# Batch 1's attention mask: loaded and converted row tile by row tile inside heads 2 to 9

## The edit

Batch 0's mask is loaded and converted in the prologue as before, but its conversions stand in two blocks of four behind the first two groups. Batch 1's mask is no longer loaded there. In heads 2 to 9 SyncE loads one row tile of it (128 KB) into the single buffer mask_late, after the head's bias tile 0, and ScalarE converts it at the end of the head. SyncE waits before each such load until the tile of the head before is converted.

```diff
-MASKS_BESIDE = -(-B * S // P // (B * NG - 1))
+MASKS_BEHIND = (0, 4, 8, 8, 8)
+LATE_MASKS = (2, 2 + T)
...
-        mask_u8 = [carve(T, S, dt=U8) for _ in range(B)]
+        mask_u8 = carve(T, S, dt=U8)
+        taken[0] += T * S // 4
...
+        mask_late = odd_parts[:, 0, 0, :].bitcast(U8)
...
             load_x(1)
-            load_mask(0)
+            sp.dma_start(mask_u8, a["mask"][0, :, :].rearrange("(t p) k -> p t k", p=P)).then_inc(mask_in, 16)
...
             store_x1(0)
-            load_mask(1)
...
-            def convert_mask(first, end):
-
-                for i in range(first, min(end, T * B)):
-                    if i % T == 0:
-                        act.wait_ge(mask_in[i // T], 16)
-                    act.activation(neg_mask[:, i // T, i % T, :], mask_u8[i // T][:, i % T, :], ACT.Copy,
-                                   scale=MASKED).then_inc(mask_done, 1)
+            def convert_mask(t):
+                act.wait_ge(mask_in, 16)
+                act.activation(neg_mask[:, 0, t, :], mask_u8[:, t, :], ACT.Copy, scale=MASKED).then_inc(mask_done, 1)
...
                     if n > 0:
                         second_part(k, n - 1)
-                    convert_mask(MASKS_BESIDE * k + n, MASKS_BESIDE * k + n + 1)
...
-                convert_mask(MASKS_BESIDE * k + QK, MASKS_BESIDE * (k + 1))
+                for t in range(MASKS_BEHIND[k], MASKS_BEHIND[k + 1]):
+                    convert_mask(t)
...
-            def head(u, parity, ahead=True, first=0):
+            def load_late_mask(u):
+
+                sp.wait_ge(mask_done, T + u - LATE_MASKS[0])
+                sp.dma_start(mask_late, a["mask"][B - 1, bass.ds((u - LATE_MASKS[0]) * P, P), :])\
+                  .then_inc(mask_late_in, 16)
+
+            def head(u, parity, ahead=True, first=0, late_mask=False):
                 for t in range(first, T):
+                    if t == 1 and late_mask:
+                        load_late_mask(u)
 
                     sp.wait_ge(pt_ready[1], T + T * u - T + t + 1)
                     load_bias(sp, u, t)
...
-            head_pairs(sp, 2, U - 2, head)
+            head_pairs(sp, *LATE_MASKS, lambda u, parity: head(u, parity, late_mask=True))
+            head_pairs(sp, LATE_MASKS[1], U - 2, head)
...
+            def convert_late_mask(u):
+                t = u - LATE_MASKS[0]
+                act.wait_ge(mask_late_in, 16 * t + 16)
+                act.activation(neg_mask[:, B - 1, bass.ds(t, 1), :].rearrange("p o k -> p (o k)"), mask_late,
+                               ACT.Copy, scale=MASKED).then_inc(mask_done, 1)
+
+            def head(u, parity, saves=True, ahead=True, late_mask=False):
...
+                    if t == T - 1 and late_mask:
+                        convert_late_mask(u)
...
-            head_pairs(act, 2, U - 2, head)
+            head_pairs(act, *LATE_MASKS, lambda u, parity: head(u, parity, late_mask=True))
+            head_pairs(act, LATE_MASKS[1], U - 2, head)
```

More of the change, by code:

```diff
@@ L189, in layer_kernel @@
         idle_set = sem("idle_set")
-        mask_in, mask_done = [sem(f"mask_in{b}") for b in range(B)], sem("mask_done")
+        mask_in, mask_late_in, mask_done = sem("mask_in"), sem("mask_late_in"), sem("mask_done")
         angle_ready, sin_ready, en_ready = sem("angle_ready"), sem("sin_ready"), sem("en_ready")
@@ L280, in load_x @@
                   .then_inc(x_in_ready[b], 16)
-            def load_mask(b):
-                sp.dma_start(mask_u8[b], a["mask"][b, :, :].rearrange("(t p) k -> p t k", p=P))\
-                  .then_inc(mask_in[b], 16)
             load_x(0)
@@ L781, in exponentials @@
                                bias=neg_max[:, parity, t:t + 1]).then_inc(probs_ready, 1)
-            def head(u, parity, saves=True, ahead=True):
+            def convert_late_mask(u):
[4 more added lines that the diff above has]
+            def head(u, parity, saves=True, ahead=True, late_mask=False):
                 for t in range(T):
```

## The program it belongs to

```python
emb = silu(sin_emb(timestep)) @ W_ada + b_ada
scale, shift = split(emb[:, None, :], 2, axis=-1)
x = ln(src) * (1.0 + scale) + shift
q, k, v = (heads(x @ W + b) for W, b in ((Wq, bq), (Wk, bk), (Wv, bv)))
scores = einsum('bhqd,bhkd->bhqk', q / sqrt(HEAD_DIM), k)
scores = scores + attention_bias
scores = where(src_mask, -inf, scores)
ctx = einsum('bhqk,bhkd->bhqd', softmax(scores), v)
x = x + (ctx @ Wo + bo)
h = ln(x) * g2 + beta2
return x + gelu2(h @ W1 + b1) @ W2 + b2
```

## Where the time went without the edit

| | |
|---|---|
| time, median of 3 | 705.39 us |
| profiled execution: its time, its span | 704.94 us, 703.1 us |
| busy: TensorE, VectorE, ScalarE, GpSimd | 674.9, 548.3, 576.9, 556.7 us |
| mask conversions (L372) | 16 x 1.051 us |
| mask additions (L699) | 224 x 2.148 us |
| DMA over the span | 172.58 MB, mean 245 GB/s |

### Profiler output for the unedited kernel

One profiled execution on the slowest core, in us unless ns is written; L12 is line 12 of the kernel. 1 busy time (PEld: TensorE's weight loads), 2 busy tenths in 40 slices (PEclk: granted clock), 3 DMA queues, 4 the chain that ended last, 5 costly groups with the idle time before them and its releaser, 6 DMA issues.

```text
span 703.1 us, 17491 instructions
## 1 busy us (share of the span) xinstructions
PE 674.9 (96%) x5670; PEld 470.6 (67%) x5670; DVE 548.3 (78%) x1007; ACT 576.9 (82%) x826; POOL 556.7 (79%) x288
## 2 busy tenths in 40 slices
PE   6978999999999999999999999999999998899997
PEld 2534656666666666666666666666666667689897
DVE  7985878888888888888888888888888876575431
ACT  3867889899889999899889999899889986877650
POOL 0428989999989999988999998899999945283590
PEclk9999999999999999999999999999999999999999
DMA  8995798998898999888988889988988850000001
GB/s 257 348 351 177 265 340 298 287 313 305 296 297 292 295 301 298 299 310 300 306 286 295 301 290 284 327 301 299 302 289 293 303 185 1 1 1 31 31 0 61
DMA packets 68876, 172.58 MB, mean 245 GB/s; under 512 B 9264, under 2 KB 26928, under 8 KB 68848
## 3 DMA queue, kind: packets, MB, share of 16 engines
q1 hardware_dynamic: 66976, 165.65, 70.8%
q10 hardware_dynamic: 1152, 4.19, 1.6%
q0 software_dynamic: 720, 2.37, 1.0%
HBM read 161.69 MB, written 10.49 MB: 245 GB/s over the span
## 4 chain that ended last, share of the span: by engine, by line
PE 64%; POOL 15%; DVE 7%; issue 6%; DMA 4%; ACT 3%; DVEq 0%; POOLq 0%; SPq 0%; ACTq 0%
PE banks L840 23%; POOL ring L699 12%; PE banks L829 12%; PE banks L853 11%; PE banks L1254 7%; PE banks L1240 5%; DVE big L756 3%; DMA x_dram<-x_b_o 2%; PE banks L826 2%; DVE ring L738 1%; POOL x_b_o L713 1%; PE banks L1217 1%; DMA ring<-in_bias 1%; PE banks L639 1%; POOL big L719 1%
## 5 line engine op out<-in xcount | busy, mean ns | idle before, releaser
L699 POOL TENSOR_TENSOR ring<-ring,neg_mask 128x1024 f32<-128x1024 f32 x224 | 472.4, 2148 | 31.7 <-DMA ring<-in_bias 31.7
L738 DVE CUSTOM_DVE_ANT_0 ring<-banks,ring 128x1024 f32<-128x1024 f32 x256 | 312.4, 1221 | 68.2 <-issue 54.6
L780 ACT ACTIVATE ring<-ring,neg_max 128x1024 f32<-128x1024 f32 x256 | 294.9, 1152 | 38.4 <-DVE neg_max L738 31.2
L840 PEld LDWEIGHTS banks<-ident,ring 128*128 128x128 f32 x2048 | 236.1, 140 | 66.2 <-DVE big L756 16.1
L840 PE MATMUL banks<-ident,ring 128*128 128x128 f32 x2048 | 268.4, 274 | 4.1 <-DVE big L756 1.4
L801 ACT ACTIVATE big<-banks 128x512 f32<-128x512 f32 x320 | 181.6, 588 | 11.5 <-PE banks L840 11.5
L829 PE MATMUL banks<-k_st,q_st 128*128 128x512 bf16 x512 | 153.3, 381 | 2.6 <-DVE big L525 1.9
L853 PE MATMUL banks<-big,v_st 128*32 128x256 f32 x2048 | 136.4, 385 | 0.0
L756 DVE COPY big<-banks 128x512 f32<-128x512 f32 x192 | 131.0, 682 | 2.1 <-PE banks L840 2.0
L853 PEld LDWEIGHTS banks<-big,v_st 128*32 128x32 f32 x2048 | 53.7, 109 | 43.5 <-issue 21.0
L829 PEld LDWEIGHTS banks<-k_st,q_st 128*128 128x128 bf16 x512 | 42.5, 98 | 50.6 <-DVE neg_max L738 30.5
(11 more groups left out here) (127 smaller groups left out, 550.6 us busy)
## 6 DMA issues: line engine op xcount, KB each, us to landing
ring<-in_bias SPq DMA_DIRECT2D x248, 512.0 KB, 4.8
q_st<-q_parts SPq DMA_DIRECT2D x64, 96.0 KB, 3.9
ring<-in_bias ACTq DMA_DIRECT2D x8, 512.0 KB, 6.8
k_st<-k_parts SPq DMA_DIRECT2D x64, 64.0 KB, 3.7
k_st<-k_parts SPq DMA_DIRECT2D x32, 96.0 KB, 3.6
ctx_all<-in_x SPq DMA_DIRECT2D x2, 1024.0 KB, 6.9
big<-in_mask SPq DMA_DIRECT2D x2, 1024.0 KB, 12.5
w<-in_W POOLq DMA_DIRECT2D x2, 1024.0 KB, 8.9
```

The source lines that it names most:

```text
L699: pool.tensor_tensor(ring[:, t, :], ring[:, t, :], neg_mask[:, bass.ds(u // H, 1), t, :].rearrange("p o k -> p (o k)"), ALU.add).then_inc( ...
L738: nc.vector.tensor_tensor_reduce(out=ring[:, t, :], in0=banks[:, s:s + 2, :].rearrange("p b n -> p (b n)"), in1=ring[:, t, :], scale=-1.0, ...
L780: act.activation(ring[:, t, :], ring[:, t, :], ACT.Exp, scale=-1.0, bias=neg_max[:, parity, t:t + 1]).then_inc(probs_ready, 1)
L840: last = nc.tensor.transpose(banks[:, pt_bank(half, t), k * P:(k + 1) * P], ring[:, t, kt * P:(kt + 1) * P], ident[:, :])
```

## A guess before measuring

It took late bias loads, then GpSimd's seven additions and a serial tail, to set the pace: 23.8 us a head in place of 15.8 for seven heads. 705.4 + 53 - 5 = 753 us, 8 times in 10 within 734 to 768.

## Timing with the edit

The kernel now needs 11.7% more time.

The changed kernel takes 788.24 us (median of 4 runs, 786.75 to 789.99); the kernel before, run beside it, 705.12 us. The ratio is 1.1172, 95% interval 1.1147 to 1.1198: 83 us slower. The profiled execution has a span of 784.9 us.

A forecast was written before the change was run, and what follows sets the result against it.

The forecast's parts named there:

- Main cause: Heads 3 to 9: SyncE's wait for the previous head's conversion delays bias tiles 1 to 7; 8 us a head.
- the length of a period: Heads 3 to 9, from one late conversion to the next: 23.8 us in place of 15.8.
- the conversion and the first landing: In each long period: conversion 1.06 us, late-mask issue and first bias tile's landing about 4.8 us.
- seven GpSimd additions back to back: In each long period: GpSimd's mask additions for tiles 1 to 5, 7 and the next head's 0, 15.0 us.
- VectorE's shift, ScalarE's exponential and its copy: End of each long period, in series before the conversion: 1.2, 1.15 and 0.59 us.
- the sum: Long period in heads 3 to 9: issue and landing, seven additions, shift, exponential, copy and conversion, 23.8 us.
- The credit for quick landings: Heads 3 to 9: bias tiles may land a little quicker with an idle queue, so 53 us instead of 56.
- its sum of 56 us: Seven long periods in heads 3 to 9, each 8 us longer than before: 56 us of loss.
- The prologue's gain of 5 us: Prologue: without batch 1's mask wait and eight conversions, the first head starts an estimated 5 us earlier.

## Afterwards

### Why the prediction had the sign right and the size wrong

**Main cause, foreseen and shown.** SyncE works off its list in order. In heads 3 to 9 it stood, after bias tile 0, in the wait for the conversion that ends the head before, and bias tiles 1 to 7 behind it were issued a head late. With a buffer for each late tile, so without that wait, the kernel took 713.16 us in place of 788.24; with the late load moved behind the bias loads, wait and buffer kept, 713.38; with a wait in that place alone put into the kernel before, over eight heads, 774.62 in place of 706.26. So about 75 of the 83 us are that wait. The Trainium skill, "DMA: Bandwidth & Descriptors", section "Anatomy of one DMA — SWDGE (gpsimd) path", says that semaphores are waited for on the issuing sequencer before dispatch, not by the DMA engines. The trace agrees: no bias load left SyncE between the wait and the conversion, and the DMA share fell to 0.53 to 0.56 in most of these heads.

**The step that failed: the length of a period, from one late conversion to the next, said to be 23.8 us, was 27.15.** The prediction let GpSimd set the pace: the conversion and the first landing 5.9 us, seven GpSimd additions back to back 15.0, then only VectorE's shift, ScalarE's exponential and its copy, 2.9. It took TensorE to follow tile by tile and to be done soon after GpSimd. In the changed kernel's trace, on average over the seven periods, the first stretch took 5.73 us, nearly as said; GpSimd took 15.9 from its first addition to the end of its seventh, as it stood 1.1 us between them; and from there to the next conversion it was 5.5 us (4.4 to 6.5) in place of 2.9. What it had wrong is which engine is waited for at the end: TensorE did not start on the head's transposes at all until the gap was over. VectorE's list has the shift of tile 1 ahead of the copy of the last head's tile 7, and TensorE's first transposes need the bank which that copy empties. So TensorE stood 9.3 us, until 212.52 us in the period that starts with the conversion at 202.44 us, and the whole head ran behind that: TensorE's work on a head filled 69.75 of 70 us in the kernel before, so it had no time to spare with which to catch up. GpSimd was done at 223.42 us, the next conversion started at 229.93. The Trainium skill, "TensorE: Matmul & The Clock Gate", section "Architectural detail: the array is 16× 32×32, not 1× 128×128", calls the queues of ScalarE and VectorE strict FIFO; the trace agrees, the copy starts at 211.78 us, where the shift that began at 210.63 us ends, and not before.

**The clock was left out of the sum.** After each gap TensorE came back at the lower level: eight transposes 1.97 us, where they take 0.87 to 1.09 at the upper one, and the granted clock from 122 to 312 us was 0.81. With 38 idle matmuls put on TensorE in each gap the clock was 1.00, the period 25.3 us and the time 773.15 us in place of 788.24. So the clock is 15 of the 83 us. That the time followed TensorE's speed, with GpSimd's additions as they were, also shows that TensorE and not GpSimd set the pace. The rest of the miss in the period, 25.3 - 23.8 = 1.5 us a head, is read from that run's trace: GpSimd stood 0.6 us between its additions, and from its last one to the conversion it was 3.8 us in place of 2.9. No run changed the order of VectorE's list, so what that order costs is not shown. The Trainium skill, "TensorE: Matmul & The Clock Gate", section "HAM oscillation — how this bites in real kernels", tells of a kernel in which each wait for data sends TensorE back to the low clock. Here the trace agrees in all seven periods: the first eight transposes behind each gap took 1.97 us. From 320 to 600 us, in heads without such a gap, the clock was 1.00.

**The credit for quick landings was hardly there.** The prediction took 3 us off its sum of 56 us, as the DMA queues would be idle. The first bias tile did land quicker, 3.20 to 4.51 us after its issue in the seven periods in place of the 4.8 assumed. But some 0.7 us lie between the conversion's end and that issue, with the late load's issue in them, so the stretch from conversion to first addition was 5.73 us in place of 5.86: 0.9 us in seven periods.

**The prologue's gain of 5 us was none.** ScalarE's 4.68 us wait and eight conversions left it, but batch 0's last four conversions now stand as one block (46.50 to 50.39 us) ahead of group 2, which started 0.3 us later than before. GpSimd's fourth x1 addition, at which its way into the heads begins, started at 55.78 us in place of 55.47. This is read from the two traces; no run took the block apart.

**The conversions cost more than nothing.** With a buffer for each late tile, so without the wait, 6.9 us of loss remained. In the heads with a conversion, TensorE waited 0.57 us at the turn for a copy that ScalarE does after it; a head there, from stack load to stack load, took (218.43 - 135.75) / 5 = 16.5 us in place of 15.8, so 8 x 0.7 = 6 us. This too is read from the traces; no run took only the conversions out. The prediction counted the conversion only inside the long periods.

Together, from 753 us: 7 x (27.15 - 23.8) = 23 us, the 3 us of credit and the 5 us of the prologue give 784 us. The last 4 us are not assigned singly; in head 2, ahead of the first gap, SyncE's stack loads already stood 1.8 us later than before (101.77 us in place of 99.97).

### What to carry to other kernels

A wait put on the list of the engine that issues loads holds back every load behind it: compare the moment at which that engine reaches the wait with the moment at which it is met, and if these lie most of a round apart, move the wait behind the prefetches or give the data its own place. When a pipeline is made to run dry, don't price the gap by the engine that first lacks its data: follow which in-order list stands still, take the whole work of the engine that starts last, and, where the trace shows a lower clock behind such gaps, price TensorE's first stretch at it.

### What was not expected of the hardware

TensorE stood still for some 9 us in each of seven heads, and behind each gap its first eight transposes took 1.97 us in place of 0.87 to 1.09. The granted clock of these first 2.1 us was 0.50, which is 1.2 GHz, behind each of the seven gaps; in the period that starts with the conversion at 202.44 us it was 0.55 from 215 to 218 us and 1.00, 2.4 GHz, from there to the next conversion. Thirty-eight idle matmuls on TensorE per gap brought the clock back to 1.00, with the bias tiles about as late as before: 788.24 to 773.15 us.
